# Criss-cross attention on eight cores: one group in two loads one transposed line fewer and transposes it on TensorE

**Profile.** The page is one execution under the profiler, slowest core; times in us unless marked ns, Lnnn a source line. Parts: engine busy times, 40 slices in busy tenths (PEclk is TensorE's granted clock), DMA queues, the critical chain, the costliest instruction groups (busy, mean ns, idle before and its releaser), DMA issues.

```text
span 517.4 us, 10608 instructions; the slowest of 8 cores (513.9 to 517.4 us)
## 1 busy us (share of the span) xinstructions
PE 480.7 (93%) x3010; PEld 362.8 (70%) x3010; DVE 306.1 (59%) x613; ACT 190.3 (37%) x549; POOL 219.7 (42%) x268
## 2 busy tenths in 40 slices
PE   2999998999899989865999999999999999999997
PEld 1767666666666656523888888887888888888885
DVE  0355544554434555246767686767676777677773
ACT  0544333433323333251542344334442444244410
POOL 1222212222222222172645665575547554656570
PEclk9999999999989999886999999999999999999999
DMA  7999999999999999976444575447544764467222
GB/s 192 311 332 319 319 325 315 321 324 319 313 326 319 311 312 262 319 259 166 162 148 174 168 245 177 155 159 244 191 148 151 244 225 141 155 214 241 86 82 82
DMA packets 26766, 119.71 MB, mean 231 GB/s; under 512 B 3262, under 2 KB 3262, under 8 KB 16606
## 3 DMA queue, kind: packets, MB, share of 16 engines
q1 hardware_dynamic: 26710, 119.03, 70.9%
HBM read 85.39 MB, written 33.55 MB: 230 GB/s over the span
## 4 chain that ended last, share of the span: by engine, by line
PE 69%; DMA 26%; DVE 1%; issue 1%; ACT 1%; SPq 0%; DVEq 0%; ACTq 0%
DMA x_lines_in<-x_lines 25%; PE ps_y L900 11%; PE ps_y L902 11%; PE ps_y L901 11%; PE ps_z L848 7%; PE ps_t L890 6%; PE ps_y L789 5%; PE ps_z L875 3%; PE ps_z L873 3%; PE ps_z L874 3%; PE ps_p L834 2%; PE ps_y L782 2%; PE ps_t L856 2%; PE ps_e L813 2%; DMA tiles<-x_rows 2%
## 5 line engine op out<-in xcount | busy, mean ns | idle before, releaser
L414 POOL TENSOR_TENSOR x_lo<-tiles,x_hi 128x512 fp32r<-128x512 f32 x64 | 82.5, 1291 | 109.6 <-ACT x_hi L501 109.6
L408 POOL COPY qk_own<-qk_row 64x128 f32<-64x128 f32 x128 | 51.4, 402 | 170.6 <-DVE qk_row L577 157.8
L900 PE MATMUL ps_y<-wv_hi,t_hi 128*128 128x512 f32 x256 | 105.9, 414 | 0.2 <-DVE t_lo L659 0.2
L902 PE MATMUL ps_y<-wv_hi,t_lo 128*128 128x512 f32 x256 | 100.5, 392 | 0.0
L901 PE MATMUL ps_y<-wv_lo,t_hi 128*128 128x512 f32 x256 | 99.8, 390 | 0.0
L508 ACT ACTIVATE t_hi<-ps_t 128x512 fp32r<-128x512 f32 x64 | 38.0, 594 | 148.9 <-PE ps_t L890 148.8
L654 DVE COPY x_turned<-ps_t 128x512 f32<-128x512 f32 x32 | 22.1, 691 | 109.9 <-PE ps_t L856 109.9
L420 POOL TENSOR_TENSOR xb<-tiles,gbv 128x512 f32<-128x512 f32 x64 | 82.5, 1291 | 1.2 <-DVE ost L689 1.2
L689 DVE SCALAR_TENSOR_TENSOR ost<-ps_y,scale,xb 128x512 f32<-128x512 f32 x64 | 47.9, 749 | 45.5 <-PE ps_y L902 44.4
L789 PE MATMUL ps_y<-tiles,wqk 128*128 128x256 f32 x256 | 65.4, 399 | 0.0
L659 DVE TENSOR_TENSOR t_lo<-ps_t,t_hi 128x512 fp32r<-128x512 f32 x64 | 44.1, 689 | 26.7 <-ACT t_hi L508 26.7
(11 more groups left out here) (65 smaller groups left out, 686.6 us busy)
## 6 DMA issues: line engine op xcount, KB each, us to landing
tiles<-x_rows SPq DMA_DIRECT2D x31, 1024.0 KB, 17.8
x_lines_in<-x_lines SPq DMA_DIRECT2D x32, 512.0 KB, 17.5
row_sums<-ost SPq DMA_DIRECT2D x64, 256.0 KB, 14.7
tiles<-x_cols SPq DMA_DIRECT2D x16, 1024.0 KB, 8.7
tiles<-row_sums SPq DMA_DIRECT2D x15, 1024.0 KB, 6.7
out<-ost SPq DMA_DIRECT2D x15, 1024.0 KB, 4.8
tiles<-x_rows SPq DMA_DIRECT2D x4, 256.0 KB, 7.9
xb<-w_v SPq DMA_DIRECT2D x1, 1024.0 KB, 20.1
```

The costliest lines, as they stand in the source:

```text
L408: nc.gpsimd.tensor_copy(own[half_rows(odd), g.n * PAIRS + pair], new[half_rows(pair), odd]).then_inc(own_ok, 1)
L414: nc.gpsimd.tensor_tensor(x_lo[:, r, :], x_col(c, r), f32(x_hi[:, r, :]), ALU.subtract).then_inc(xcl_ok, 1)
L900: nc.tensor.matmul(bank, t_hi[:, r, l], wv_hi[:, ck, :], start=ck == 0, stop=False)
L902: last = nc.tensor.matmul(bank, t_lo[:, r, l], wv_hi[:, ck, :], start=False, stop=ck == CK - 1)
```

**Timings so far.**

- time, median of 3 runs: 520.16 us (518.97 to 520.88)
- the profiled execution: its time, its span: 518.95 us, 517.4 us
- spans of the eight cores: 513.9 to 517.4 us
- busy: PE, DVE, ACT, POOL: 93%, 59%, 37%, 42%
- moved by DMA: 119.71 MB, of it 85.39 MB read and 33.55 MB written
- queue, share of 16 DMA engines over the span: 70.9%
- chain that ended last: PE 69%, DMA 26% (25% of it the loads into x_lines_in)
- row stage: about 0 to 235 us of the span

**Task.**

```python
# x (4, 512, 128, 128), Wq and Wk (64, 512), Wv (512, 512), all float32
q = jnp.einsum('oc,bchw->bohw', Wq, x) + bq[None, :, None, None]
k = jnp.einsum('oc,bchw->bohw', Wk, x) + bk[None, :, None, None]
v = jnp.einsum('oc,bchw->bohw', Wv, x) + bv[None, :, None, None]
energy_H = jnp.einsum('bchw,bciw->bhwi', q, k)          # along a column; its diagonal is set to -inf
energy_H = jnp.where(diag, -jnp.inf, energy_H)
energy_W = jnp.einsum('bchw,bchj->bhwj', q, k)          # along a row
attn = jax.nn.softmax(jnp.concatenate([energy_H, energy_W], axis=-1), axis=-1)
attn_H, attn_W = attn[..., :h], attn[..., h:]
out = jnp.einsum('bciw,bhwi->bchw', v, attn_H) + jnp.einsum('bchj,bhwj->bchw', v, attn_W)
return gamma[0] * out + x
```

**Patch.** Even groups still load two transposed lines and transpose two. Odd groups load one and transpose three. Loads go by pairs of groups in HBM: 4 KB a partition for an even group, 2 KB for an odd one, 6 KB apart from pair to pair. The ring of transposed lines was three groups of two lines (6 lines) and is now 8 single lines; a line's copy out waits for the row sum of the line eight before it. Lines still go to the two PSUM banks in turn, counted over all transposed lines, so that the three lines of an odd group use bank A, bank B and bank A again.

```diff
--- before.py
+++ after.py
@@ -37,8 +37,10 @@
 NC = WH // LINES
 TILE = LINES * C
 GP = LINES * P
-LOADED = 2
-TURNED = LINES - LOADED
+LOADED = (2, 1)
+LOADED_MOST = max(LOADED)
+TURNED_TWO = 2 * LINES - sum(LOADED)
+TURNED_ALL = H // LINES // 2 * TURNED_TWO
 PAIRS = LINES // 2
 OWN = LINES * WH
 HALF = WH // 2
@@ -46,7 +48,7 @@
 L_RING = 3
 C_RING = 3
 S_RING = 2
-T_RING = 3
+T_RING = 8
 O_RING = 4
 PAD = 1024
 AHEAD = 7
@@ -93,7 +95,19 @@
 
     def turned(self, r):
 
-        return self.n * TURNED + r - LOADED
+        first = self.n // 2 * TURNED_TWO + self.s * (LINES - LOADED[0])
+        return first + r - LOADED[self.s]
+
+    def turned_lines(self):
+
+        return range(LOADED[self.s], LINES)
+
+    def turn_free(self, r):
+
+        if self.turned(r) < T_RING:
+            return 0
+        return next(g.line(r2) + 1 for g in map(Group, range(self.n)) for r2 in g.turned_lines()
+                    if g.turned(r2) == self.turned(r) - T_RING)
 
     def all_line(self, r):
 
@@ -122,8 +136,8 @@
 
 
         tiles = sb("tiles", [P, X_RING, TILE])
-        x_lines_in = sb("x_lines_in", [P, L_RING, LOADED * C])
-        x_turned = sb("x_turned", [P, T_RING, TURNED * C])
+        x_lines_in = sb("x_lines_in", [P, L_RING, LOADED_MOST * C])
+        x_turned = sb("x_turned", [P, T_RING, C])
 
         x_hi = sb("x_hi", [P, LINES, C], F32R)
         x_lo = sb("x_lo", [P, LINES, C], F32R)
@@ -235,8 +249,8 @@
             return tiles[:, g.n % X_RING, :]
 
         def x_row(g, r):
-            if r >= LOADED:
-                return x_turned[:, g.n % T_RING, (r - LOADED) * C:(r - LOADED + 1) * C]
+            if r >= LOADED[g.s]:
+                return x_turned[:, g.turned(r) % T_RING, :]
             return x_lines_in[:, g.n % L_RING, r * C:(r + 1) * C]
 
         def x_col_slot(c):
@@ -263,7 +277,7 @@
         def _(sp):
             def tile_done(g):
 
-                sp.wait_ge(xt_mm, (g.n + 1) * TURNED)
+                sp.wait_ge(xt_mm, g.turned(LINES))
 
             def load_x(g):
                 last = row(g.n - X_RING)
@@ -275,7 +289,10 @@
                 if g.n >= L_RING:
 
                     sp.wait_ge(z_mm, (g.n - L_RING + 1) * LINES)
-                sp.dma_start(x_lines_in[:, g.n % L_RING, :], x_lines[g.n]).then_inc(xt_in[g.n % L_RING], 16)
+                first = g.s * LOADED[0] * C
+                size = LOADED[g.s] * C
+                sp.dma_start(x_lines_in[:, g.n % L_RING, 0:size],
+                             x_lines[g.n // 2, :, first:first + size]).then_inc(xt_in[g.n % L_RING], 16)
 
             def load_cols(c):
                 if c.n < C_RING:
@@ -488,7 +505,7 @@
             def keep_turned(g, r):
 
                 act.wait_ge(xt_mm, g.turned(r) + 1)
-                wait(act, z_mm, (g.n - T_RING + 1) * LINES)
+                wait(act, z_mm, g.turn_free(r))
                 nc.scalar.activation(x_row(g, r), ps_t[0][:, :], ACT.Copy).then_inc(turned_ok[0], 1)
 
             def xc_high(c, r):
@@ -527,8 +544,8 @@
                     row_factor(weigh)
                 if weigh:
                     pt_high(weigh)
-                for r in range(LOADED, LINES):
-                    if turn and turn.turned(r) % 2 == 0:
+                for r in turn.turned_lines() if turn else ():
+                    if turn.turned(r) % 2 == 0:
                         keep_turned(turn, r)
                 if WV_SPLIT <= g < WV_SPLIT + 2:
                     wv_high(2 * (g - WV_SPLIT))
@@ -650,7 +667,7 @@
             def keep_turned(g, r):
 
                 dve.wait_ge(xt_mm, g.turned(r) + 1)
-                wait(dve, z_mm, (g.n - T_RING + 1) * LINES)
+                wait(dve, z_mm, g.turn_free(r))
                 nc.vector.tensor_copy(x_row(g, r), ps_t[1][:, :]).then_inc(turned_ok[1], 1)
 
             def zt_low(c, r):
@@ -713,8 +730,8 @@
                 if now:
                     keep_sums(now, 0)
                     keep_sums(now, 1)
-                for r in range(LOADED, LINES):
-                    if turn and turn.turned(r) % 2 == 1:
+                for r in turn.turned_lines() if turn else ():
+                    if turn.turned(r) % 2 == 1:
                         keep_turned(turn, r)
                 if g == WV_SPLIT:
                     scale_bias()
@@ -877,7 +894,7 @@
             def transpose_stats():
 
                 pe.wait_ge(exp_ok, NR)
-                pe.wait_ge(turned_ok[0], (NR * TURNED + 1) // 2)
+                pe.wait_ge(turned_ok[0], (TURNED_ALL + 1) // 2)
                 nc.tensor.transpose(ps_t[0][0:H // 2, 0:P], row_top[:, :], ident[:, :])
                 nc.tensor.transpose(ps_t[0][0:H // 2, P:2 * P], row_sum[:, :], ident[:, :]).then_inc(stat_mm, 1)
 
@@ -912,7 +929,7 @@
                 if weigh:
                     transpose_exps(weigh)
                 if project:
-                    for r in range(LOADED, LINES):
+                    for r in project.turned_lines():
                         transpose_x(project, r)
                 if energy:
                     energies(energy)
@@ -977,7 +994,8 @@
 
             "x_rows": rows.reshape(CK, P, NR, GP).transpose(2, 1, 0, 3).reshape(NR, P, TILE),
 
-            "x_lines": rows.reshape(C, NR, LINES, W)[:, :, :LOADED].transpose(1, 3, 2, 0).reshape(NR, P, LOADED * C),
+            "x_lines": rows.reshape(C, NR // 2, 2 * LINES, W)[:, :, [s * LINES + r for s in range(2) for r in range(LOADED[s])]]
+            .transpose(1, 3, 2, 0).reshape(NR // 2, P, sum(LOADED) * C),
 
             "x_cols": own.reshape(C, H, NC, LINES).transpose(2, 1, 3, 0).reshape(NC, P, TILE),
             **weights,
```

**Forecast.** DMA loads and TensorE were taken as close limits of the row stage. TensorE's 190.0 + 7.0 + 11.0 us plus 0.5 us of waits made 208.5 against 207.3 us, column stage unchanged: 520.5 us, range 515.0 to 525.0.

**After the run.** Run time stayed within half a per cent, down by 0.36%.

The changed kernel takes 517.81 us (median of 14 runs), the kernel before, timed in turn with it, 519.67 us (median of 14); the ratio is 0.9964, with a 95% interval of 0.9954 to 0.9973. It is 0.36% faster. A few runs were slowed by a lower granted clock on one or both dies; they are left out of every ratio.

The account below looks back on a forecast made before the run.

Parts of the forecast that it names:

- Loads bound the row stage and TensorE is close behind: Row stage: DMA engines all busy at 319 GB/s; TensorE waits 14.1 us for loaded lines, its own pace 6.13 us a group.
- A third line costs 0.44 us of transposes and 0.69 us of waiting for its PSUM bank: Odd groups on TensorE: transposes add 7.0 us over 16 lines, stalls for the first line's bank 11.0 us.
- The waits for loaded lines nearly all go, but for 0.5 us: Row stage: DMA falls to 6.2 us a group; about 0.5 us of waits stay at the end, beside weights and column tiles.
- TensorE needs 190.0 us for 31 groups, so waits are worth 17.3 us: Row stage: 31 groups at 6.13 us against 207.3 us real; the 17.3 us between is all a lighter load can give.
- Sixteen third lines in the stage: Between first and last group's row sums: 16 added lines, 7.0 us of transposes and 11.0 us of bank stalls.
- On the faster side the bank stall is hidden, or the slow stretches vanish, and the row stage ends 6 us earlier: Row stage, strongest contrary case: stall mostly hidden or slow stretches gone on every core; about 514 us; chance of faster 0.30.

**Why the prediction was wrong, and what it had right.**

The forecast was 520.5 us, from a sum that put the changed kernel 1.2 us later (on the 519.0 us of the profiled execution that would be 520.2 us), with no change within 0.5% as the likeliest case; measured were 517.8 us against 519.7 us, 0.36% faster (ratio 0.9954 to 0.9973). The change is as small as forecast and the time lies in the range given, but it went the other way.

**The main cause of the outcome.** In the row stage two limits stand side by side, and the longer one sets the pace; they do not add. Before, the loads set it, and TensorE waited for them: 2.1 MB a group at 319 GB/s is 6.6 us, and the first 26 iterations took 171.5 us, 6.6 us each. After, TensorE sets it, at 6.72 us (174.8 us for 26) and without a wait for a load. The four combinations, each measured:

| | two lines transposed | third line in odd groups |
|---|---|---|
| two lines loaded in each group | 519.7 us (before) | 520.6 us |
| one line loaded in odd groups | 506.6 us | 517.8 us (the change) |

All but the first have a ring of 8 transposed lines, and the upper right one has each group's lines in one unbroken block in HBM; with this ring and such blocks, two lines loaded and two transposed, 20 iterations took 131.0 us, against 131.3 us before, so neither explains the differences. The lower row reads its lines 6 KB apart; that distance was not tested by itself, but with lighter loads alone 315 to 319 GB/s were moved over it, as much as before the change. The kernel of 506.6 us leaves out one line of each odd group and sums another twice, so it shows a price and could not be used. Lighter loads alone gave 13 us. Third lines alone cost about 1 us, not distinguishable from nothing (ratio 0.9988 to 1.0026), since TensorE did them in time in which it waited for loads. With the third lines there, lighter loads gave only 2.8 us; with the lighter loads there, the third lines cost 11.2 us. The change sheds 13 us of one limit and raises the other so far that 1.9 us are left.

- **"Loads bound the row stage and TensorE is close behind."** Right: with the loads lightened and nothing else, TensorE ran at its bare pace of 6.13 us a group and the time fell by 13 us.
- **"A third line costs 0.44 us of transposes and 0.69 us of waiting for its PSUM bank."** Right, and close: odd iterations grew from 6.13 us to 7.22 us (bank emptied by ScalarE) and 7.34 us (by VectorE), 1.15 us on average against 1.13 forecast. With eight short matmuls put between the second and the third line, iterations were 6.84 and 6.96 us and the kernel 512.0 us, 5.8 us less. The Trainium skill says in "Perfetto Trace Analysis", section "Matmuls", that independent matmul groups should rotate through PSUM banks so that copies out overlap the next matmuls; this trace agrees, since two banks serve two lines a group without a wait and the third one waits 0.46 or 0.57 us.
- **"The waits for loaded lines nearly all go, but for 0.5 us."** Right: 14.1 us before, none after on the same core.
- **"TensorE needs 190.0 us for 31 groups, so waits are worth 17.3 us."** This is the step that failed. It multiplied 31 iterations by 6.13 us, but the last two iterations, 29 and 30, have no projection and no transposes of x left; they take 4.05 and 4.55 us in the changed kernel, where nothing is late. TensorE's bare need is 29 x 6.13 + 8.6 = 186.4 us, so the kernel before lost 20.9 us on core 4, the one that the forecast was read from, not 17.3. (With two transposed lines and lighter loads they take 4.37 and 4.57 us on the cores where no load is late, which makes it 186.7 us.) The 3.6 us turn the sum around: it becomes 204.9 against 207.3 us from the first group's row sums to the last's, and 204.1 us were measured (26.55 to 230.69 us). Forecast was a last group 1.2 us later, measured was one 1.3 us earlier on that core (231.99 to 230.69 us). In the trace of before those two iterations took 6.26 and 5.49 us, with a load wait of 1.82 us and matmuls at the lower clock in them, which hid how short they are.
- **"Sixteen third lines in the stage."** Fifteen lie between the first and the last row sums; the sixteenth lies in the start, before group 0's row sums, which begin 1.6 us later (24.6 to 26.2 us, means of eight cores). The forecast let the start stay where it was. So it had about 1.1 us too much in the stage and 1.6 us too little before it, and one error covers the other: that its time came out within 3 us is in part luck.
- **What the forecast did not look at: the other cores.** It was made on one core, but the time is that of the slowest. Waits for loads differ from core to core and TensorE's pace does not: before, group 31's row sums began at 229.4 to 233.2 us, after at 229.7 to 230.7 us. The mean came down by 0.6 us, the slowest by 2.5 us. On average over 16 runs of the kernel before and 13 of the changed one, the slowest core's span went from 518.1 to 516.1 us, the mean core's from 516.1 to 515.1 us. So about half of the 1.9 us is that the cores came together. With third lines and full loads in blocks (520.6 us) it shows the other way round: in the profiled run six cores needed the same time for the row stage as in the changed kernel, and one late core, with 3.8 us of waits for loads, set the time.
- **"On the faster side the bank stall is hidden, or the slow stretches vanish, and the row stage ends 6 us earlier."** The stall was not hidden. The slow stretch after the longest wait did vanish: on core 4 the granted clock from 212 to 220 us rose from 0.79 to 1.00. The slowest core's last group began 2.5 us earlier, not 6.

Where the time went within a run: the changed kernel starts 1.6 us later and loses 3.3 us in the first 26 iterations, and gains 5.5 us in the last five, where 4.2 MB of weights and column tiles stand in the same queue. There the kernel before waited up to 2.47 us at a time on core 4, and its next matmuls ran at the 1.2 GHz level (granted clock 0.54 from 212.4 to 214.2 us and 0.79 from 212 to 220 us; 1.00 in the latter after the change). With the change in the last five odd groups alone the kernel took 514.55 us, 3.3 us less than with it everywhere (its lines lie in unbroken blocks, the changed kernel's 6 KB apart).

What stays open is part of the start. In the profiled runs of the three kernels that transpose only two lines of the early odd groups (lighter loads alone; full loads 8 KB apart with two lines transposed; the change in the last five odd groups), group 0's row sums begin at 25.2 to 25.3 us in the mean over the cores; in the changed kernel and the two with its third lines and full loads, at 26.1 to 26.2 us (with energies put ahead of the third line, at 25.7). So about 1 of the 1.6 us is the third line of group 1. The other 0.6 us, against 24.6 us before, is in all of them and its cause was not tested. On core 4 of the changed kernel it shows before the third line is reached: the first transposes began at 15.46 instead of 15.00 us and took 1.51 instead of 1.04 us.

**What to carry to other kernels.**

Where two limits lie within some per cent, work moved from one to the other gains at most the distance to where they meet: measure the bare pace of both sides first, here 6.13 us for TensorE with light loads, before moving a whole share of the work. Count iterations by what they contain; the last ones of a software pipeline are short, and the waits in them hide it. Move work only where the queue is truly late (the change in five of the 16 odd groups gave 5.1 us, in all of them 1.9 us), and when a third item shares two banks, put other work ahead of it.

**What the hardware showed that was not expected.**

- **The distance between pieces in HBM.** With every group's two lines read as 4 KB a partition but 8 KB from one to the next, the kernel took 532.5 us instead of 519.9, and with third lines 534 instead of the 520.6 us that the same work took with each group in one unbroken block. The cores were hit unevenly: with two lines transposed, the 26 iterations took from 177.0 to 187.8 us over the cores of one run. The changed kernel's own loads lie 6 KB apart and showed no such loss: with its loads and TensorE's bare pace, 315 to 319 GB/s were moved. The Trainium skill has in "DMA: Bandwidth & Descriptors", section "Latency and other measured facts", that a row pitch in HBM of a large power of two slows copies, with figures for pitches from 512 KiB to 8 MiB. One of the cures that it names, tiles laid out contiguously, is the one that worked here. Whether 8 KB is slow for the same reason was not tested.
- **A busy DMA share is not a limit.** The changed kernel shows DMA shares of 0.98 and 0.99 at 290 to 302 GB/s on core 4 from 60 to 180 us, and not one wait for a load there; the kernel before shows 1.00 at 319 GB/s from 100 to 140 us, and waits. What told the two apart were the waits and the median time to landing (10.3 instead of 17.8 us for an x tile). The Trainium skill says in "Perfetto Trace Analysis", section "Identifying the Most-Contended Engine", that the occupancy of the 16 DMA engines misleads; this trace agrees, with nearly the same share in both kernels.
